# A head's factor of the hyperbolic distance moved from ScalarE's logarithm to a VectorE multiplication, and the six passes of a unit put in another order

## The chip, the cores and the metric

The kernel runs on one core of one Trainium2 chip. The metric is the time of one execution on the device in microseconds (us); lower is better. The core has four compute engines, each with its own instruction stream: TensorE (PE, matrix products), ScalarE (ACT, functions of elements), VectorE (DVE) and GpSimd (POOL). They wait for each other through semaphores. SyncE (SP) starts the DMA transfers.

## The reference

The input is 4 sequences of 2048 tokens with 256 channels. The reference computes a layer norm, an attention with 16 heads of 16 channels, a layer norm, a residual sum, and then a soft mixture of experts with the same frame around it. Six heads are ordinary softmax attention, six use normalised queries and keys, and four are hyperbolic. Only the hyperbolic ones matter here:

```python
inner = einsum(q, k) - tq * tk
arg = maximum(-curv * inner, 1.0 + 1e-07)
dis = sqrt(1.0 / curv) * arccosh(arg)        # curv: one number per head
scores = 1.0 / (eps + dis) + causal_bias
out = softmax(scores) @ v
```

The kernel computes arccosh(x) as ln(x + sqrt(x*x - 1)), a square root as exp(0.5 ln(..)), and a reciprocal as exp(-ln(..)), so that ScalarE needs only Ln and Exp.

## The kernel before

The program has three stages: `block_project` (projections and rotary factors, stored to DRAM), `block_attend` (all attention) and `block_experts`. Both the change and the prediction concern `block_attend`.

The work of a sequence is cut into units of 128 keys by up to 512 queries (`UNITS`, 40 a sequence). Of the 40 units, 24 lie fully below the diagonal, and 16 lie on it: 4 of each width 512, 384, 256 and 128 queries. The causal mask makes the last three narrower. So there are `NK` = 160 hyperbolic units, each of four heads: 112 of full width (96 off the diagonal, 16 on it), and 16 of each narrower width. The twelve other heads give 480 plain units, of which ScalarE does one exponential per half.

The order of all work is written out ahead, in `NSLOT` = 960 slots. In every slot ScalarE does one plain exponential (`exp_plain`, line 1093, two heads) and then, nearly always, one pass of a hyperbolic unit. `hyp_passes` deals out the passes: `PERIOD` lists six of them, so a unit takes six slots, and the passes of one unit are spread over more than one period. Each pass is one ScalarE instruction over all four heads (up to 128x2048), except `logdist`, which is four.

What a hyperbolic unit n goes through, with its lines:

- TensorE computes the four scores into two PSUM banks in turn, and VectorE clamps each into buffer `A` (task `take`, line 1263), four and three slots before the pass `log`. `A` has three places, so a unit's place is free again when the product with the values of unit n-3 is done.
- GpSimd squares `A` into `EH` in two halves of two heads (`square`, line 1152). `EH` has one place.
- ScalarE: `log` (line 1099) and `root` (line 1104) on `EH` give the square root.
- The root is added to `A`: heads 0 and 1 by VectorE (`add_root`, line 1217), heads 2 and 3 by GpSimd (`add_root`, line 1157).
- ScalarE: `dist` (line 1110) is the arccosh. `logdist` (lines 1112 to 1117) is the logarithm of factor times distance plus 1e-6. The factor `k["root"]`, one number per head, is given as the instruction's scale, which holds for a whole instruction; therefore four instructions, one per head. `inverse` (line 1122) is Exp(-x).
- GpSimd subtracts the row's largest score `M`, again in two halves (`subtract`, line 1167); for a unit on the diagonal it adds the mask after each half (line 1172).
- ScalarE: `values` (line 1127) is the last Exp, and TensorE multiplies by V (`values`, line 991).

GpSimd's stream for each n is: add the root of n-1, square n (two), subtract n-1 (two). An engine's stream is in order: a waiting instruction holds up all behind it.

Beside this, VectorE works off side tasks of which the largest part are the chunks: TensorE computes scores into the two side banks and VectorE reduces each to a row maximum (line 1251). TensorE's stream puts the scores of slot s+1, then the side tasks and products of slot s. `side_plan` spreads the chunks over the slots by estimated costs: a slot has a budget `SIDE_US`, from which the takes, the root's addition and other fixed tasks are deducted, and chunks of `CHUNK_US` fill what is left.

## Time and profile before

| what | value |
|---|---|
| median of 3 runs | 3925.6 us (3921.58 to 3932.16) |
| the profiled execution | 3932.84 us |
| its span, first to last instruction | 3931.0 us |
| ScalarE busy over the span | 2916.9 us, 74% |
| TensorE, VectorE, GpSimd busy | 2788.6, 2446.3, 1928.1 us |
| window 535 to 3195 us, which is the attention | ScalarE busy 2448.7 of 2660 us |

Busy time is the time in which an engine has an instruction in flight; waiting at a semaphore does not count, but an instruction that has started and is held up inside counts as busy. A chain ended by the last instruction of the program is of little use here, since all stages follow each other; what bounds the attention is to be read from the window of that stage.

### The profile page before, as it was taken

The numbers are of one execution on the slowest core, as the hardware profiler recorded it, in microseconds if no ns is written. First come the engines' busy times: TensorE is split into PE (matmuls) and PEld (weight loads), VectorE is DVE, ScalarE is ACT, GpSimd is POOL, SyncE is SP. The second block draws the span as 40 slices with busy tenths as digits, with TensorE's granted clock in tenths as the row PEclk, the third lists the DMA queues.
The fourth block names the chain that finished last, engine by engine and source line by source line (L and its number), as shares of the span: only waits on it lengthen the run. The fifth ranks groups of instructions, "written<-read, shape, count | busy, mean of one in ns | idle before, by whom it ended". The sixth has DMA issues, their size and how long they took to land. (4 is left out here: it accounts for less than half of the span.)

```text
span 3931.0 us, 46699 instructions
## 1 busy us (share of the span) xinstructions
PE 2788.6 (71%) x15484; PEld 1215.2 (31%) x15484; DVE 2446.3 (62%) x4599; ACT 2916.9 (74%) x3433; POOL 1928.1 (49%) x1242
## 2 busy tenths in 40 slices
PE   5666668778778777777777777878777654664746
PEld 3444432222223232212223221222222123553635
DVE  5777667777667677737677763767674216446364
ACT  4444459899997989899889999889989944233242
POOL 3444436566665656566556566556657721011010
PEclk8877778989998888879888987889898777776777
DMA  2344360201102220200402020040000031101000
GB/s 84 99 110 110 89 124 5 38 8 27 21 2 52 37 42 6 36 10 16 65 11 44 4 42 6 19 60 12 11 2 5 3 79 43 43 21 64 0 21 21
DMA packets 132034, 146.72 MB, mean 37 GB/s; under 512 B 47232, under 2 KB 116480, under 8 KB 131840
## 3 DMA queue, kind: packets, MB, share of 16 engines
q1 hardware_dynamic: 131840, 144.21, 17.3%
q8 instruction: 112, 1.84, 0.2%
q14 instruction: 82, 0.67, 0.1%
HBM read 91.76 MB, written 52.43 MB: 37 GB/s over the span
## 5 line engine op out<-in xcount | busy, mean ns | idle before, releaser
L1251 DVE TENSOR_REDUCE b_mxp<-b_side 128x1 f32<-128x512 f32 (+3 forms) x1600 | 901.9, 606 | 381.0 <-PE b_side L1010 197.7
L1167 POOL TENSOR_TENSOR b_A<-b_A,b_M 128x1024 f32<-128x1024 f32 (+3 forms) x320 | 646.1, 2031 | 633.3 <-ACT b_A L1122 601.5
L1093 ACT ACTIVATE b_E<-b_score 128x1024 f32<-128x1024 f32 x960 | 849.8, 885 | 124.1 <-PE b_score L971 70.6
L1152 POOL TENSOR_TENSOR b_EH<-b_A 128x1024 f32<-128x1024 f32 (+3 forms) x320 | 518.5, 1635 | 269.0 <-DVE b_A L1263 268.6
L991 PE MATMUL b_out<-b_E,b_V 128*17 128x512 f32 (+3 forms) x3840 | 534.7, 632 | 0.1
L1157 POOL TENSOR_TENSOR b_A<-b_A,b_EH 128x1024 f32<-128x1024 f32 (+3 forms) x160 | 406.5, 2540 | 110.9 <-ACT b_EH L1104 110.5
L1010 PE MATMUL b_side<-b_KS,b_QS 102*128 102x512 bf16 (+3 forms) x1040 | 358.8, 373 | 99.9 <-DVE b_mxp L1251 81.1
L1116 ACT ACTIVATE b_A<-b_A,k_eps_dis,k_root 128x512 f32<-128x512 f32 (+3 forms) x640 | 425.7, 739 | 0.0
L967 PE MATMUL b_score<-b_QS,b_KS 102*128 102x512 bf16 x960 | 307.0, 392 | 166.1 <-ACT b_E L1093 163.7
L1217 DVE TENSOR_TENSOR b_A<-b_A,b_EH 128x1024 f32<-128x1024 f32 (+3 forms) x160 | 217.5, 1359 | 328.9 <-ACT b_EH L1104 328.0
L1263 DVE TENSOR_SCALAR b_A<-b_side 128x512 f32<-128x512 f32 (+3 forms) x640 | 360.1, 603 | 45.8 <-PE b_side L1021 39.1
L967 PE MATMUL b_score<-k_QS,k_KS 102*128 102x512 bf16 x960 | 298.4, 383 | 105.7 <-ACT b_E L1093 97.0
L1459 POOL TENSOR_TENSOR c_XN<-c_XN,c_beta 128x256 f32 x64 | 50.9, 823 | 560.4 <-DVE c_XN L1531 560.4
L1110 ACT ACTIVATE b_A<-b_A 128x2048 f32<-128x2048 f32 (+3 forms) x160 | 264.3, 1652 | 46.0 <-POOL b_A L1157 25.3
L1127 ACT ACTIVATE b_A<-b_A 128x2048 f32<-128x2048 f32 (+3 forms) x160 | 264.8, 1655 | 40.6 <-POOL b_A L1172 39.9
L1099 ACT ACTIVATE b_EH<-b_EH,k_m_one 128x2048 f32<-128x2048 f32 (+3 forms) x160 | 278.5, 1741 | 0.0
L1104 ACT ACTIVATE b_EH<-b_EH 128x2048 f32<-128x2048 f32 (+3 forms) x160 | 264.4, 1653 | 0.3
L1122 ACT ACTIVATE b_A<-b_A 128x2048 f32<-128x2048 f32 (+3 forms) x160 | 263.2, 1645 | 0.0
L1010 PE MATMUL b_side<-k_KS,k_QS 102*128 102x512 bf16 (+3 forms) x560 | 196.5, 381 | 54.0 <-DVE b_mxp L1251 42.4
L1010 PEld LDWEIGHTS b_side<-b_KS,b_QS 102*128 102x128 bf16 x1040 | 100.8, 99 | 422.3 <-DVE b_mxp L1251 307.2
L967 PEld LDWEIGHTS b_score<-b_QS,b_KS 102*128 102x128 bf16 x960 | 82.5, 103 | 361.1 <-ACT b_E L1093 272.6
L411 POOL TENSOR_TENSOR a_QK<-a_T 128x256 f32<-128x256 f32 x64 | 58.2, 910 | 268.6 <-DVE a_T L489 268.6
(213 smaller groups left out, 4632.8 us busy)
## 6 DMA issues: line engine op xcount, KB each, us to landing
parts<-a_TS SPq DMA_DIRECT2D x32, 768.0 KB
k_QS<-parts SPq DMA_DIRECT2D x48, 256.0 KB
b_QS<-parts SPq DMA_DIRECT2D x48, 256.0 KB
v_dram<-a_V SPq DMA_DIRECT2D x16, 544.0 KB, 3.0
b_V<-v_dram SPq DMA_DIRECT2D x16, 544.0 KB, 3.8
a_X<-x SPq DMA_DIRECT2D x16, 512.0 KB, 7.5
y_dram<-b_YT SPq DMA_DIRECT2D x64, 128.0 KB, 2.0
c_Y<-y_dram SPq DMA_DIRECT2D x4, 2048.0 KB, 8.3
```

The costliest lines, as they stand in the source:

```text
L967: ins = t.matmul(score[half][:, x, c0:QT], KS[at][0:KROWS, h, kb * P:(kb + 1) * P], QS[at][0:KROWS, h, qt * QT + c0:(qt + 1) * QT], start= ...
L991: ins = t.matmul(obank[hyp][32 * h:32 * h + PW, c0:QT], V[:, v_at[b, g], kb, PW * h:PW * h + PW], probs[:, h, c0:QT], start=(kb == 0), sto ...
L1010: ins = t.matmul(out[:, 0:wide], QS[at][0:KROWS, h, q:q + P], KS[at][0:KROWS, h, c * QT:c * QT + wide], start=True, stop=not diag)
L1093: a.activation(E[:, n % 2, 2 * half:2 * half + 2, c0:QT], score[half][:, :, c0:QT], ACT.Exp).then_inc(e_ready, 1)
L1099: a.activation(x, x, ACT.Ln, bias=k["m_one"][:, :]).then_inc(ln1_done, 1)
L1116: ins = a.activation(x, x, ACT.Ln, bias=k["eps_dis"][:, :], scale=k["root"][:, h:h + 1])
L1127: a.activation(x, x, ACT.Exp).then_inc(x_ready, 1)
L1152: g.tensor_tensor(hyp_tile(EH, n, half), x, x, ALU.mult).then_inc(sq_done, 1)
L1157: g.tensor_tensor(x, x, hyp_tile(EH, n, 1), ALU.add).then_inc(sum_pool, 1)
L1167: ins = g.tensor_tensor(x, x, M[:, hh, c0:QT], ALU.subtract)
L1251: v.tensor_reduce(mxp[:, j * G + h, c:c + 1], src[:, 0:wide], AX_X, ALU.min if g == HYP_G else ALU.max).then_inc(side_free, 1)
L1263: v.tensor_scalar(A[:, u % 3, h, c0:QT], src[:, c0:QT], ARG_MIN, None, ALU.max).then_inc(side_free, 1)
```

## The change

`PERIOD` gets another order: `inverse` of the unit before stands between `root` and `dist`, and `values` of the unit before between `dist` and `logdist`. `logdist` becomes one instruction over four heads without a scale. VectorE has a new instruction `scale` over the whole unit (two operands in SBUF: `A`, and `k["root"]` repeated along the queries), in the slot after `dist`, ahead of that slot's side tasks. It waits for `dist`, and `logdist` waits for it. GpSimd's stream becomes: square n (two), add the root of n, subtract n-1 (two). The planner's slot budget goes from 2.1 to 2.35 us, and 1.5 us a unit are deducted from it for `scale`.

```diff
--- before.py
+++ after.py
@@ -55,15 +55,15 @@
 NSLOT = B * BSLOT
 NK = B * NU
 HYP_FIRST, HYP_LAST = 6, NSLOT - 2
-PERIOD = ("log", "root", "values", "dist", "logdist", "inverse")
+PERIOD = ("log", "root", "inverse", "dist", "values", "logdist")
 
 PACE = 2
 LOADING = {HYP_G: 40, MIX_G: 40, STD_G: 74}
 
 
 STEPS, TIGHT = (0, 2, 3, 5, 6, 8, 9), (0, 1, 2, 2, 3, 4, 5)
-SIDE_US, EARLY_US, EARLY = 2.1, 3.0, 6
-TAKE_US, ADD_US, CHUNK_US, MISC_US = 0.68, 1.1, 0.6, 0.69
+SIDE_US, EARLY_US, EARLY = 2.35, 3.0, 6
+TAKE_US, ADD_US, CHUNK_US, MISC_US, SCALE_US = 0.68, 1.1, 0.6, 0.69, 1.5
 
 
 def stack_rows():
@@ -92,8 +92,8 @@
 
 def hyp_passes():
 
-    order = [(what, n - 1 if what == "values" else n) for n in range(NK) for what in PERIOD]
-    order.append(("values", NK - 1))
+    order = [(what, n - 1 if what in ("inverse", "values") else n) for n in range(NK) for what in PERIOD]
+    order += [("inverse", NK - 1), ("values", NK - 1)]
     at, where = {}, {}
     for m, (what, n) in enumerate(order):
         s = HYP_FIRST + m * (HYP_LAST - HYP_FIRST) // (len(order) - 1)
@@ -117,6 +117,7 @@
             flow[s].append(("take", n, h))
             load[s] += TAKE_US
         load[where["root", n] + 1] += ADD_US
+        load[where["dist", n] + 1] += SCALE_US
     for b in range(B):
         for qt in range(NQT):
             n = b * NU + UNITS.index((qt, 0))
@@ -838,9 +839,9 @@
         storing = sem("storing")
         rz_ready, split_step, least_done, hyp_dve, hyp_act, mask_step = map(
             sem, ["rz_ready", "split_step", "least_done", "hyp_dve", "hyp_act", "mask_step"])
-        sq_done, ln1_done, root_done, sum_dve, sum_pool, ln2_done, ln3_done, rec_done, sub_done = map(
-            sem, ["sq_done", "ln1_done", "root_done", "sum_dve", "sum_pool", "ln2_done", "ln3_done", "rec_done",
-                  "sub_done"])
+        sq_done, ln1_done, root_done, sum_dve, sum_pool, ln2_done, scale_done, ln3_done, rec_done, sub_done = map(
+            sem, ["sq_done", "ln1_done", "root_done", "sum_dve", "sum_pool", "ln2_done", "scale_done", "ln3_done",
+                  "rec_done", "sub_done"])
 
         def hyp_unit(n):
 
@@ -1110,11 +1111,9 @@
                     a.activation(x, x, ACT.Ln).then_inc(ln2_done, 1)
 
                 def log_of_distance(n):
-                    act.wait_ge(ln2_done, n + 1)
-                    for h in range(G):
-                        x = A[:, n % 3, h, first_query(*UNITS[n % NU]):QT]
-                        ins = a.activation(x, x, ACT.Ln, bias=k["eps_dis"][:, :], scale=k["root"][:, h:h + 1])
-                    ins.then_inc(ln3_done, 1)
+                    x = hyp_tile(A, n)
+                    act.wait_ge(scale_done, n + 1)
+                    a.activation(x, x, ACT.Ln, bias=k["eps_dis"][:, :]).then_inc(ln3_done, 1)
 
                 def inverse(n):
                     x = hyp_tile(A, n)
@@ -1174,11 +1173,10 @@
                     ins.then_inc(sub_done, 1)
 
                 for n in range(NK + 1):
-                    if n:
-                        add_root(n - 1)
                     if n < NK:
                         square(n, 0)
                         square(n, 1)
+                        add_root(n)
                     if n:
                         subtract(n - 1, 0)
                         subtract(n - 1, 1)
@@ -1215,6 +1213,12 @@
                     dve.wait_ge(root_done, n + 1)
                     x = hyp_tile(A, n, 0)
                     v.tensor_tensor(x, x, hyp_tile(EH, n, 0), ALU.add).then_inc(sum_dve, 1)
+
+                def scale(n):
+                    x = hyp_tile(A, n)
+                    dve.wait_ge(ln2_done, n + 1)
+                    v.tensor_tensor(x, x, k["root"][:, :].unsqueeze(2).to_broadcast([P, *x.shape[1:]]),
+                                    ALU.mult).then_inc(scale_done, 1)
 
                 def split(b, g, qt, before):
 
@@ -1297,6 +1301,8 @@
                     for what, n in passes.get(s - 1, []):
                         if what == "root":
                             add_root(n)
+                        if what == "dist":
+                            scale(n)
                     for tile, end in enumerate(ends):
                         if end[0] == s:
                             evacuate(tile)
```

## Rows read from the trace of the kernel before

**Rows 1.** Window of the attention: length, busy time (instructions) by engine, clock, DMA.

```profile
535.00:3195.00 2660.00, 2043.03 (x11781) 654.40 (x11782) 1718.37 (x2943) 2448.70 (x2475) 1662.55 (x927) 0.87 0.14 24
```

**Rows 2.** ScalarE's waits in 535:3195: who <- for whom, us, times, longest.

```profile
ACT b_E L1093 <- PE b_score L971: 60.2, 48, 4.4
ACT b_E L1093 <- PE b_score L967: 52.7, 52, 5.2
ACT b_A L1127 <- POOL b_A L1172: 39.9, 34, 2.9
ACT b_A L1110 <- POOL b_A L1157: 25.3, 37, 2.3
ACT b_A L1110 <- DVE b_A L1217: 20.0, 26, 1.6
```

**Rows 3.** ScalarE groups in 535:3195: count | busy us, mean ns | idle before.

```profile
L1116 ACT ACTIVATE b_A<-b_A,k_eps_dis,k_root 128x512 f32<-128x512 f32 (+3 forms) x640 | 425.7, 739 | 0.0
L1099 ACT ACTIVATE b_EH<-b_EH,k_m_one 128x2048 f32<-128x2048 f32 (+3 forms) x160 | 278.5, 1741 | 0.0
```

**Rows 4.** ScalarE timeline, full-width unit: start us, duration us, line.

```profile
1519.08 1.91 ACT L1104 ACTIVATE b_EH<-b_EH 128x2048 f32<-128x2048 f32 x1
1520.88 1.02 ACT L1093 ACTIVATE b_E<-b_score 128x1024 f32<-128x1024 f32 x1
1521.78 1.91 ACT L1127 ACTIVATE b_A<-b_A 128x2048 f32<-128x2048 f32 x1
1523.58 1.03 ACT L1093 ACTIVATE b_E<-b_score 128x1024 f32<-128x1024 f32 x1
1524.57 1.91 ACT L1110 ACTIVATE b_A<-b_A 128x2048 f32<-128x2048 f32 x1
1526.38 1.00 ACT L1093 ACTIVATE b_E<-b_score 128x1024 f32<-128x1024 f32 x1
```

**Rows 5.** GpSimd timeline of full-width units; in brackets the idle before.

```profile
1503.67 2.35 POOL L1157 TENSOR_TENSOR b_A<-b_A,b_EH 128x1024 f32<-128x1024 f32 x1 [0.82 <-ACT b_EH L1104]
...
1515.56 4.68 POOL L1167 TENSOR_TENSOR b_A<-b_A,b_M 128x1024 f32<-128x1024 f32 x2 [2.64 <-ACT b_A L1122]
1521.07 3.41 POOL L1157 TENSOR_TENSOR b_A<-b_A,b_EH 128x1024 f32<-128x1024 f32 x1 [0.83 <-ACT b_EH L1104]
1524.44 3.74 POOL L1152 TENSOR_TENSOR b_EH<-b_A 128x1024 f32<-128x1024 f32 x2
```

**Rows 6.** GpSimd groups by shape, 500:3200: subtraction of narrower halves, and the mask.

```profile
L1172 POOL TENSOR_TENSOR b_A<-b_A,k_neg_up 128x256 f32<-128x256 f32 x128 | 102.5, 801 | 10.0
L1167 POOL TENSOR_TENSOR b_A<-b_A,b_M 128x768 f32<-128x768 f32 x32 | 58.1, 1815 | 93.4 <-ACT b_A L1122 93.4
L1167 POOL TENSOR_TENSOR b_A<-b_A,b_M 128x512 f32<-128x512 f32 x32 | 40.6, 1269 | 71.8 <-ACT b_A L1122 71.8
L1167 POOL TENSOR_TENSOR b_A<-b_A,b_M 128x256 f32<-128x256 f32 x32 | 23.3, 727 | 5.8 <-ACT b_A L1122 5.4
```

**Rows 7.** VectorE timeline beside rows 4: add, four takes, chunks.

```profile
1521.02 1.23 DVE L1217 TENSOR_TENSOR b_A<-b_A,b_EH 128x1024 f32<-128x1024 f32 x1 [0.33 <-ACT b_EH L1104]
1522.16 2.48 DVE L1263 TENSOR_SCALAR b_A<-b_side 128x512 f32<-128x512 f32 x4
...
1525.80 1.62 DVE L1251 TENSOR_REDUCE b_mxp<-b_side 128x1 f32<-128x256 f32 x3 [0.19 <-PE b_side L1014]
```

**Rows 8.** Two GpSimd subtractions back to back, and VectorE's small operations meanwhile.

```profile
1643.72 4.65 POOL L1167 TENSOR_TENSOR b_A<-b_A,b_M 128x1024 f32<-128x1024 f32 x2 [4.38 <-ACT b_A L1122]
...
1643.88 2.22 DVE L1235 TENSOR_TENSOR b_mres<-b_mrow,b_mparts 128x16 f32<-128x16 f32 x1
1646.14 2.28 DVE L1237 CAST b_mparts<-b_mres 128x16 bf16<-128x16 f32 x1
```

**Rows 9.** VectorE's waits at its root addition, 535:3195; and the page's chunk group.

```profile
DVE b_A L1217 <- ACT b_EH L1104: 328.0, 79, 14.1
...
L1251 DVE TENSOR_REDUCE b_mxp<-b_side 128x1 f32<-128x512 f32 (+3 forms) x1600 | 901.9, 606 | 381.0 <-PE b_side L1010 197.7
```

## The prediction

> **What bounds the kernel now.** I read the split of the span by windows first, then ScalarE's waits and its groups of instructions, then the timelines of the four engines over one full-width unit. The window of the attention shows ScalarE busy for 2448.7 of 2660 us, VectorE for 1718.4 and GpSimd for 1662.6 [rows 1]. So ScalarE bounds this stage, and its stream is a fixed list; the stage lasts as long as that list plus the waits in it. The waits are small: 112.9 us in all for scores of TensorE, 39.9 us before `values` for GpSimd's mask addition, 45.3 us before `dist` for the two root additions [rows 2]. With small rests the idle time is 2660 - 2449 = 211 us. Whatever shortens a pass of ScalarE shortens the stage, as long as its inputs are there in time; the question about this change is whether they are.
>
> **Part 1, four logarithms become one.** `logdist` is busy for 425.7 us in 640 instructions. The same function over four heads with a bias is `log`: 278.5 us in 160 [rows 3]. The new pass should cost that, so ScalarE's list loses 147 us, 0.92 us a unit. The bounds: nothing, if a four-head pass with the distance's data cost as much as four small ones, and some 160 us, if it went as fast as the passes without a bias (1.91 us in [rows 4]). I take 147, since the row of `log` has the same function, shape and kind of bias.
>
> **Part 2, the new order, walked through for a full-width unit off the diagonal.** Time zero is the end of `root`(n), 1519.08 + 1.91 = 1520.99 in [rows 4]. A plain exponential takes 0.90 us until the next instruction starts, a full pass 1.80 (starts 1520.88, 1521.78, 1523.58), and ScalarE begins the next one 0.1 us before the last ends. Under the new order: exponential at -0.1, `inverse`(n-1) from 0.8 to 2.7, exponential, `dist`(n) from 3.5 to 5.4, exponential from 5.3, and `values`(n-1) could start at 6.2.
>
> GpSimd adds the root first. Alone this takes 2.35 us; when VectorE adds its half at the same moment it takes 3.41 [rows 5]. The difference, 1.06 us, is the length of VectorE's addition: one of them stands still while the other runs, and after zero the pair is done at 3.5 whichever goes first. Only then do the two subtractions of n-1 start, 4.68 us [rows 5], and end at 8.2. ScalarE is there at 6.2, so it waits 2.0 us. Before the change the subtraction came three passes ahead of `values` instead of two and had GpSimd to itself, and only units with a mask waited [rows 2].
>
> There are 96 units off the diagonal: 96 x 2.0 = 192 us. For the 64 on the diagonal the subtraction includes two mask additions of 0.80: 2 x (2.34 + 0.80) = 6.3 us at full width, and with 1.82, 1.27 and 0.73 for a narrower half [rows 6] 5.2, 4.1 and 3.1 us. The passes of the narrower units I scale from 1.80 by width (1.35, 0.9, 0.45). The same walk gives waits of 3.35 us (n-1 of 512 columns with mask, n of 384), 2.7, 2.1, and 1.7 for the last (n-1 of 128, n full; most of it before `dist`, where the full additions are now awaited after a short `inverse`). Sixteen of each: 16 x 9.85 = 158 us. Part 2 alone is 350 us. Its bounds are 0, if ScalarE came to `values` 2 us later for other reasons everywhere, and about 410: where plain units are narrow, the three exponentials ahead of `values` are shorter than 0.90 us (by width, down to a quarter), and ScalarE arrives earlier, by some 0.4 us in the mean over all units.
>
> **Part 3, the multiplication on VectorE.** The trace has no such instruction. It handles 2048 elements where the root addition handles 1024 in 1.06 us, with two SBUF operands too, so 2.1 us alone at full width and 1.6, 1.1 and 0.55 at the others. That is 160 instructions and 292 us more on an engine with 1718 of 2660 us busy, so by its sum VectorE is no bound. The cost is where it falls. It may start at 5.5, when `dist` ends. VectorE has before it the add (ends 1.2 if it goes first), four takes (2.5 us [rows 7]) and about two chunks of 0.6 [rows 9] with gaps: it reaches `scale` between 3.7 and 6. GpSimd's first subtraction ends at 3.5 + 2.34 = 5.84 and the second would follow at once.
>
> What happens at such a boundary is seen in [rows 8]. GpSimd does two subtractions from 1643.72 in 4.65 us, thus with a boundary at about 1646.05. VectorE's operation on 16 columns waits 2.22 us, until 1646.10; the next one then waits 2.28 us, until the second subtraction ends. A waiting VectorE instruction got in between two queued GpSimd instructions. With 16 columns this costs GpSimd nothing; `scale` would push the second subtraction back by 2.1 us, and so `values` to a wait of 4.1. The Trainium skill (SBUF — State Buffer, "SBUF: two separate sides") calls the shared port pair an exclusive lock that whichever instruction starts first keeps to its end; taken alone for GpSimd's queued pair, it would let the second subtraction start first. By that reading the sum is that of the first rival below; the rows above, with VectorE's operation done 0.05 us behind the first subtraction, speak for the other.
>
> How often: VectorE was ahead of `root`'s end, and so waited, in 79 of 160 additions [rows 9]. It is the same engines with longer waits for ScalarE, so somewhat more after. If it is late, GpSimd adds first, VectorE at 2.4 to 3.5, and its takes and chunks last beyond 6: `scale` then waits until 8.2, runs to 10.3 ahead of the squares, which take 3.74 [rows 5] and end at 14.05 where `log`(n+1) could have started at 13.7, a wait of 0.4. Where there are no chunks it is always early. I take half of the units off the diagonal as hit: 48 x 2.1 + 48 x 0.4 = 120 us. A unit on the diagonal offers three boundaries instead of one; with nine of ten hit, 0.9 x 16 x (1.6 + 1.1 + 0.55 + 2.1) = 77 us. Part 3 is 197 us, between 38 (never hit) and 286 (always).
>
> **Part 4, the rest.** The new waits replace the 40 us that stood before `values`, and of the 113 us for scores I let two thirds go, 75 us, because TensorE and VectorE catch up while ScalarE stands at `values` (bounds 0 and all). The last unit's passes reach two slots further: 2 x 2.7 = 5 us. The planner's budget, 6 x 2.35 - 1.5, leaves chunks as much room per unit as 6 x 2.1, so I cost it at nothing; its cover is VectorE's slack, and if that goes, a period cannot be shorter than VectorE's work, near 20 us in stretches dense with chunks, which is inside Part 3's upper bound. The new product's place in `A` is free two slots later, still two slots ahead of the take that needs it: nothing. SyncE's loads wait for later slots and are hidden as before.
>
> **Sum.** -147 + 350 + 197 - 40 - 75 + 5 = +290 us on the profiled 3932.8 gives 4223. That execution lies 7 us above the median of 3925.6, so I forecast 4215 us, 7.4% slower.
>
> **Rivals.** First, never between: GpSimd's queued instruction keeps its turn, or VectorE is always late. For it: the rule quoted, and the 81 additions at which VectorE was not waiting. Against: [rows 8]. Time: -147 + 350 + 38 - 40 - 75 + 5 = +131, 4057 us. Second, always between: for it, the chunk-free stretches and a VectorE that gains lead while ScalarE waits; against, the 1600 chunks. Then -147 + 350 + 286 - 110 + 5 = +384, 4310 us. Third, faster: the subtraction ends before ScalarE needs it, at the one place between `inverse` and `values`. It decides from the point at which ScalarE reaches `values` 8.2 us after `root` or later; then only the 147 us are left, 3779 us. For it: all four engines feed one another, and the old waits of 211 us may be absorbed. Against: 2 us a unit are missing, and those old waits average 1.3. Fourth, the waits come to the 0.92 us a unit that the logarithm saves: no change, 3925.
>
> **Chances.** Forecast 0.50, first rival 0.22, second 0.20, faster 0.05, no change 0.03. A measurement of this kernel cannot tell a difference under 0.3% from none; so faster 0.05, same 0.03, slower 0.92. The range for 8 in 10 goes from just under the first rival to about the second: 4040 to 4310.
>
> **What would show it.** Right: ScalarE's `logdist` at about 1.74 us mean and 279 us busy; its largest wait in the attention the one before `values` for GpSimd's subtraction, two to four us each, over nearly all units; GpSimd's idle time before the subtraction nearly gone; second halves of the subtraction, or their first, lasting up to 4.4 us; `scale` at 2.1 alone and up to 4.4 us. Wrong: `values` without a wait, or a large wait before `logdist` or for scores instead, or subtractions that never exceed 2.4 us.

## The result, and the profile after

The changed kernel takes 4288.7 us, the median of 4 runs (4283.45 to 4291.52), against 3925.5 for the kernel before; the ratio is 1.092 (95% interval 1.090 to 1.094). The profiled execution took 4283.45 us with a span of 4281.5. The forecast was 4215 us in a range of 4040 to 4310. So the direction held, and the loss was 363 us where 290 were forecast. The mechanism held for the new order. For the multiplication the total came out near for other waits than the forecast ones, as the step by step account below shows.

The attention's window, to be laid beside [rows 1]. It is cut at the same 535 us and is 349.7 us longer. The stage itself, from its first plain exponential to the end of the last `values`, runs from 521.49 to 3192.80 us before and from 514.54 to 3543.95 us after: it is 358 us longer, and the stage ahead of it ended 7 us earlier (in the other runs its end scatters in the same way, with first exponentials between 512.6 and 521.6 us). The profiled executions differ by 350.6 us. So the change lies in this stage.

```profile
535.00:3544.70 3009.70, 2164.79 (x11743) 679.91 (x11743) 2131.50 (x3088) 2330.44 (x1993) 1916.75 (x926) 0.82 0.13 21
```

ScalarE's busy time fell by 118 us, from 2448.7 to 2330.4, and its idle time rose by 468, from 211 to 679. (The logarithm alone gave 147.5 us. Instructions that follow each other at once overlap by 0.1 us, and one that starts after a wait does not, which would explain a busy time that fell by less. That is argued from the starts in the timeline, not measured apart.) What the idle time is, from the waits of ScalarE in this window (us, times, longest), to be laid beside [rows 2]:

```profile
ACT b_A L1126 <- POOL b_A L1166: 199.6, 81, 4.4
ACT b_A L1126 <- POOL b_A L1171: 134.2, 52, 7.0
ACT b_E L1094 <- PE b_score L968: 92.6, 93, 2.8
ACT b_A L1111 <- DVE b_A L1215: 89.6, 68, 5.2
ACT b_A L1116 <- DVE b_A L1220: 63.9, 41, 4.3
ACT b_E L1094 <- PE b_score L972: 61.4, 61, 2.3
ACT b_EH L1100 <- POOL b_EH L1151: 18.6, 26, 1.3
```

| ScalarE waits before | before, us | after, us | difference | forecast |
|---|---|---|---|---|
| `values` (L1127, after L1126) | 40 | 334 | +294 | about +465 |
| a plain exponential, for scores | 113 | 154 | +41 | -75 |
| `dist` | 45 | 96 | +51 | at most +27 |
| `logdist` | 0 | 64 | +64 | 0 |
| `log` | 0 | 19 | +19 | +19 |

TensorE's granted clock over the window fell from 0.87 to 0.82, and its busy time rose from 2043 to 2165 us. How much of the 41 us for scores comes with that is not shown. It is not the clock alone: the run order_only below had 0.82 too, and only 71 us of these waits.

The four groups of the page that show the engines' side (count | busy us, mean ns | idle before):

```profile
L1166 POOL TENSOR_TENSOR b_A<-b_A,b_M 128x1024 f32<-128x1024 f32 (+3 forms) x320 | 767.5, 2410 | 155.3 <-ACT b_A L1121 148.9
L1151 POOL TENSOR_TENSOR b_EH<-b_A 128x1024 f32<-128x1024 f32 (+3 forms) x320 | 685.6, 2160 | 44.8 <-DVE b_A L1267 44.8
L1220 DVE TENSOR_TENSOR b_A<-b_A,k_root 128x2048 f32<-128x2048 f32 (+3 forms) x160 | 421.5, 2634 | 34.3 <-ACT b_A L1111 34.1
L1116 ACT ACTIVATE b_A<-b_A,k_eps_dis 128x2048 f32<-128x2048 f32 (+3 forms) x160 | 278.2, 1739 | 64.0 <-DVE b_A L1220 63.9
```

GpSimd's halves of the subtraction went from 2031 to 2410 ns in the mean and its squares from 1635 to 2160; both only got longer because they are held up inside. Its idle time before the subtraction fell from 633 to 155 us, and it is now the engine that ScalarE waits for there. GpSimd is not short of time for all that: its idle time before the root addition rose from 111 to 915 us. The multiplication averages 2634 ns. The one logarithm costs 278.2 us, as Part 1 of the prediction took it from the row of `log`.

The two cases of the walk stand in the timeline almost as written. First a unit in which VectorE was early (ScalarE's rows, then GpSimd's, then VectorE's; start us, duration us):

```profile
1826.20 1.91 ACT L1111 ACTIVATE b_A<-b_A 128x2048 f32<-128x2048 f32 x1
1832.82 1.91 ACT L1126 ACTIVATE b_A<-b_A 128x2048 f32<-128x2048 f32 x1 [3.80 <-POOL b_A L1166]
...
1826.06 6.74 POOL L1166 TENSOR_TENSOR b_A<-b_A,b_M 128x1024 f32<-128x1024 f32 x2
...
1828.14 2.45 DVE L1220 TENSOR_TENSOR b_A<-b_A,k_root 128x2048 f32<-128x2048 f32 x1 [1.87 <-ACT b_A L1111]
```

`dist` ended at 1828.11. VectorE began the multiplication at 1828.14, was held until GpSimd's first half was done (about 1828.4), went ahead of the second half and held that up: two subtractions that take 4.68 us back to back in [rows 5] took 6.74. `values` waited 3.80 us. The next subtraction pair starts at 1846.48, 20.42 us later; six slots of 2.7 us and the walk's wait of 4.1 us make 20.3. Then one in which VectorE was late:

```profile
1664.71 1.91 ACT L1126 ACTIVATE b_A<-b_A 128x2048 f32<-128x2048 f32 x1 [1.72 <-POOL b_A L1166]
...
1656.70 2.35 POOL L1156 TENSOR_TENSOR b_A<-b_A,b_EH 128x1024 f32<-128x1024 f32 x1 [4.82 <-ACT b_EH L1105]
1659.42 5.26 POOL L1166 TENSOR_TENSOR b_A<-b_A,b_M 128x1024 f32<-128x1024 f32 x2 [0.36 <-ACT b_A L1121]
1664.63 5.80 POOL L1151 TENSOR_TENSOR b_EH<-b_A 128x1024 f32<-128x1024 f32 x2
...
1658.66 1.48 DVE L1215 TENSOR_TENSOR b_A<-b_A,b_EH 128x1024 f32<-128x1024 f32 x1
1663.05 3.77 DVE L1220 TENSOR_TENSOR b_A<-b_A,k_root 128x2048 f32<-128x2048 f32 x1
```

`root` ended at 1656.63, but VectorE came to its addition only at 1658.66. It got its turn behind GpSimd's addition and kept the subtraction back by some 0.6 us (5.26 instead of 4.68). The multiplication waited from 1663.05 for the end of the second subtraction and then stood before the squares, which took 5.80 instead of 3.74. `values` waited 1.72 us. Of the 96 pairs of subtractions off the diagonal, 24 lasted 6.7 us or more, 64 between 4.75 and 6.5, and 8 were undisturbed. The run no_mult below, without any multiplication, has 55 pairs between 4.75 and 6.5 and none above: the middle group is largely the work of VectorE's root addition.

### The profile page after: what moved, and what is told of

Read it like the earlier page. It is cut to its first block and busy times, and to the rows that moved or that the text cites. A ratio compares the mean times of both kernels' runs of the same rounds, so it can differ in the third digit from the quotient of the medians.

```text
span 4281.5 us, 46379 instructions
## 1 busy us (share of the span) xinstructions
PE 2909.5 (68%) x15484; PEld 1239.4 (29%) x15484; DVE 2866.1 (67%) x4759; ACT 2800.3 (65%) x2953; POOL 2184.3 (51%) x1242
## 5 line engine op out<-in xcount | busy, mean ns | idle before, releaser
L1166 POOL TENSOR_TENSOR b_A<-b_A,b_M 128x1024 f32<-128x1024 f32 (+3 forms) x320 | 767.5, 2410 | 155.3 <-ACT b_A L1121 148.9
L1156 POOL TENSOR_TENSOR b_A<-b_A,b_EH 128x1024 f32<-128x1024 f32 (+3 forms) x160 | 356.6, 2229 | 915.0 <-ACT b_EH L1105 915.0
L1151 POOL TENSOR_TENSOR b_EH<-b_A 128x1024 f32<-128x1024 f32 (+3 forms) x320 | 685.6, 2160 | 44.8 <-DVE b_A L1267 44.8
L992 PE MATMUL b_out<-b_E,b_V 128*17 128x512 f32 (+3 forms) x3840 | 556.5, 655 | 0.4 <-issue 0.4
L1011 PE MATMUL b_side<-b_KS,b_QS 102*128 102x512 bf16 (+3 forms) x1040 | 400.8, 416 | 197.9 <-DVE b_mxp L1255 154.9
L1126 ACT ACTIVATE b_A<-b_A 128x2048 f32<-128x2048 f32 (+3 forms) x160 | 264.4, 1653 | 334.1 <-POOL b_A L1166 199.6
L1220 DVE TENSOR_TENSOR b_A<-b_A,k_root 128x2048 f32<-128x2048 f32 (+3 forms) x160 | 421.5, 2634 | 34.3 <-ACT b_A L1111 34.1
L1215 DVE TENSOR_TENSOR b_A<-b_A,b_EH 128x1024 f32<-128x1024 f32 (+3 forms) x160 | 255.1, 1594 | 230.8 <-ACT b_EH L1105 230.7
L1116 ACT ACTIVATE b_A<-b_A,k_eps_dis 128x2048 f32<-128x2048 f32 (+3 forms) x160 | 278.2, 1739 | 64.0 <-DVE b_A L1220 63.9
L1100 ACT ACTIVATE b_EH<-b_EH,k_m_one 128x2048 f32<-128x2048 f32 (+3 forms) x160 | 278.5, 1741 | 22.2 <-POOL b_EH L1151 18.6
L1011 PE MATMUL b_side<-k_KS,k_QS 102*128 102x512 bf16 (+3 forms) x560 | 216.5, 418 | 101.3 <-DVE b_mxp L1255 80.3
L992 PE MATMUL b_out<-b_A,b_V 128*17 128x512 f32 (+3 forms) x1280 | 202.0, 708 | 1.9 <-ACT b_A L1126 1.9
```

What stands on the lines that cost most here:

```text
L992: ins = t.matmul(obank[hyp][32 * h:32 * h + PW, c0:QT], V[:, v_at[b, g], kb, PW * h:PW * h + PW], probs[:, h, c0:QT], start=(kb == 0), sto ...
L1011: ins = t.matmul(out[:, 0:wide], QS[at][0:KROWS, h, q:q + P], KS[at][0:KROWS, h, c * QT:c * QT + wide], start=True, stop=not diag)
L1100: a.activation(x, x, ACT.Ln, bias=k["m_one"][:, :]).then_inc(ln1_done, 1)
L1116: a.activation(x, x, ACT.Ln, bias=k["eps_dis"][:, :]).then_inc(ln3_done, 1)
L1151: g.tensor_tensor(hyp_tile(EH, n, half), x, x, ALU.mult).then_inc(sq_done, 1)
L1156: g.tensor_tensor(x, x, hyp_tile(EH, n, 1), ALU.add).then_inc(sum_pool, 1)
```

## The experiments

Every kernel was run beside the kernel before on the same chip; the changes in us are against that kernel's median in the same comparison (3917 to 3924).

| kernel | median us | ratio, 95% interval | change us |
|---|---|---|---|
| one_log | 3840.3 | 0.980 (0.977 to 0.982) | -77 |
| order_only | 4157.9 | 1.061 (1.059 to 1.063) | +241 |
| no_mult | 4055.6 | 1.036 (1.033 to 1.039) | +138 |
| reduce_instead | 4123.9 | 1.054 (1.051 to 1.056) | +207 |
| four_scalars | 4441.5 | 1.132 (1.129 to 1.135) | +517 |
| whole_subtract | 4272.0 | 1.089 (1.085 to 1.093) | +348 |
| old_order_mult | 4240.6 | 1.081 (1.077 to 1.084) | +316 |
| fused_subtract | 4060.7 | 1.035 (1.032 to 1.038) | +136 |
| budget_only | 3982.0 | 1.017 (1.015 to 1.018) | +65 |
| changed_half_reduce | 4206.3 | 1.074 (1.072 to 1.076) | +289 |
| before_half_reduce | 3870.0 | 0.988 (0.987 to 0.990) | -47 |
| fused_no_budget | 4150.8 | 1.060 (1.058 to 1.061) | +234 |

### The parts one by one

**one_log**: the kernel before, with one logarithm.

```diff
-                    for h in range(G):
-                        x = A[:, n % 3, h, first_query(*UNITS[n % NU]):QT]
-                        ins = a.activation(x, x, ACT.Ln, bias=k["eps_dis"][:, :], scale=k["root"][:, h:h + 1])
-                    ins.then_inc(ln3_done, 1)
+                    x = hyp_tile(A, n)
+                    a.activation(x, x, ACT.Ln, bias=k["eps_dis"][:, :]).then_inc(ln3_done, 1)
```

> The kernel before with `logdist` as one instruction over four heads without the factor; nothing else changed, and the factor of a head is left out of the computation. Theory (Part 1 is worth its 147 us as long as GpSimd's work fits): 3775 to 3795 us, waits before `values` and `dist` at about 85 us as before. Rival (another engine stands just behind ScalarE, so the pass is worth little in any order): 3880 us or more, with the waits for scores grown by about 100 us.

Measured: 3840.3 us, 77 less. It lies between the two expected ranges. ScalarE's waits for scores:

```profile
ACT b_E L1093 <- PE b_score L967: 95.1, 91, 5.3
ACT b_E L1093 <- PE b_score L971: 77.1, 72, 4.4
```

They sum to 172 us where [rows 2] have 113. So 59 of the 147 us went straight back into waits for scores: a faster ScalarE meets TensorE, whose stream also waits for VectorE to empty the side banks. (The run before_half_reduce below bears this out: with half of the reductions' columns left out, the waits for scores fall from 113 to 63 us.) In the old order the logarithm is worth about half of its busy time.

**order_only**: the new order, with the planner's new budget and its deduction.

```diff
-                    act.wait_ge(scale_done, n + 1)
-                    a.activation(x, x, ACT.Ln, bias=k["eps_dis"][:, :]).then_inc(ln3_done, 1)
+                    act.wait_ge(ln2_done, n + 1)
+                    for h in range(G):
+                        x = A[:, n % 3, h, first_query(*UNITS[n % NU]):QT]
+                        ins = a.activation(x, x, ACT.Ln, bias=k["eps_dis"][:, :], scale=k["root"][:, h:h + 1])
+                    ins.then_inc(ln3_done, 1)
...
-                        if what == "dist":
-                            scale(n)
```

> The changed kernel with the four per-head logarithms of before and without the multiplication on VectorE: the new order and the new slot budget alone. Theory (the order takes the time of one pass from between `inverse` and `values`, 2.0 us a full unit): 4150 to 4210 us, with 270 to 330 us of waits before `values`. Rival (the order is harmless by itself, the multiplication makes the waits): 3925 to 3990 us.

Measured: 4157.9 us, 241 more, inside the theory's range. ScalarE's waits before `values` and for scores:

```profile
ACT b_A L1128 <- POOL b_A L1168: 169.7, 92, 2.7
ACT b_A L1128 <- POOL b_A L1173: 114.1, 53, 5.6
ACT b_E L1094 <- PE b_score L972: 39.1, 36, 3.9
ACT b_E L1094 <- PE b_score L968: 31.8, 40, 3.2
```

Before `values` 284 us, for scores 71. Here the waits for scores did fall, by 42 us: ScalarE's standing at `values` lets TensorE catch up, as Part 4 said. But the next run shows that this holds only while ScalarE keeps its slower logarithm.

**no_mult**: the changed kernel without the multiplication.

```diff
-                    act.wait_ge(scale_done, n + 1)
+                    act.wait_ge(ln2_done, n + 1)
...
-                        if what == "dist":
-                            scale(n)
```

> The changed kernel without the multiplication on VectorE: the new order and one logarithm, the factor left out of the computation. Theory: order_only less 147 us, so 4010 to 4060 us, waits before `values` about 300 us; then the multiplication accounts for the other 230 to 280 us of the change. Rival: at most 3850 us, if the order is harmless.

Measured: 4055.6 us, 102 less than order_only. Against the kernel before it is +138 us where the changed kernel is +363, so the multiplication costs 225 us here (233 between the medians themselves, whose comparisons differ by 8 us in the kernel before). ScalarE's waits:

```profile
ACT b_A L1126 <- POOL b_A L1166: 160.9, 87, 2.6
ACT b_A L1126 <- POOL b_A L1171: 111.6, 52, 5.6
ACT b_A L1111 <- DVE b_A L1215: 69.7, 59, 5.2
ACT b_E L1094 <- PE b_score L972: 57.0, 59, 4.0
ACT b_E L1094 <- PE b_score L968: 56.0, 62, 2.8
```

273 us before `values` with no multiplication on VectorE. This is the order with the root additions, 1.7 us a unit. The waits for scores are back at 113 us, as in the kernel before, though VectorE has nothing new to do. And VectorE's lead is already gone; this is its wait at the root addition, to be laid beside [rows 9]:

```profile
DVE b_A L1215 <- ACT b_EH L1105: 267.4, 44, 15.9
```

### What the multiplication costs

ScalarE's waits in no_mult and in the changed kernel, all in us:

| wait before | no_mult | changed | difference | forecast for Part 3 |
|---|---|---|---|---|
| `values`, off the diagonal | 161 | 200 | +39 | +101 |
| `values`, on the diagonal | 112 | 134 | +23 | +77 |
| `logdist` | 0 | 64 | +64 | 0 |
| a plain exponential, for scores | 113 | 154 | +41 | 0 |
| `dist` | 79 | 96 | +17 | 0 |
| `log` | 2 | 19 | +17 | +19 |

These make 200 of the 225 us.

**reduce_instead**: the same length on VectorE with one SBUF operand, into a small tile that nobody reads.

```diff
-                    v.tensor_tensor(x, x, k["root"][:, :].unsqueeze(2).to_broadcast([P, *x.shape[1:]]),
-                                    ALU.mult).then_inc(scale_done, 1)
+                    v.tensor_reduce(junk[:, :], x, AX_X, ALU.max).then_inc(scale_done, 1)
```

> The changed kernel with the multiplication replaced by a reduction on VectorE over the same 128x2048 elements into a tile that nobody reads: about the same length alone (2.1 us), same place, same semaphores, but one SBUF operand; the factor is left out of the computation. If the multiplication costs by holding off GpSimd and being held off by it, this comes near no_mult, 4040 to 4110 us, with subtractions of at most 2.4 us. If it costs by occupying VectorE (late takes and chunks, late scores), it comes near the changed kernel, 4230 to 4290 us.

Measured: 4123.9 us, 14 above the first range and far from the second. GpSimd's subtraction and squares, and the reduction itself:

```profile
L1167 POOL TENSOR_TENSOR b_A<-b_A,b_M 128x1024 f32<-128x1024 f32 (+3 forms) x320 | 702.7, 2208 | 126.0 <-ACT b_A L1122 120.1 <-DVE b_M L1278 4.6 <-DVE b_mxp L1255 0.3
L1152 POOL TENSOR_TENSOR b_EH<-b_A 128x1024 f32<-128x1024 f32 (+3 forms) x320 | 517.4, 1636 | 39.6 <-DVE b_A L1267 39.6
...
L1221 DVE TENSOR_REDUCE b_junk<-b_A 128x4 f32<-128x2048 f32 (+3 forms) x160 | 313.3, 1958 | 39.3 <-ACT b_A L1112 39.1
```

The squares are back at 1636 ns and the subtraction at 2208, both as in no_mult (1635 and 2207; the root addition still falls into the subtraction there). The reduction averages 1958 ns where the multiplication has 2634. At full width it takes 2.27 to 2.29 us in all 112 cases; the shortest multiplication takes 2.28 us, the longest 4.24. So both are equally long alone, and the reduction is never held up. Of the 225 us, 69 come with two microseconds of VectorE in this place (+207 against +138), and 156 with what this operation does to GpSimd and GpSimd to it (+363 against +207). The reduction also writes next to nothing, so the run does not tell whether the second operand or the full-size output makes the difference. It was not tried to give the multiplication its operands otherwise than in SBUF, since all PSUM banks are taken.

**four_scalars**: four instructions with a per-partition scalar.

```diff
-                    v.tensor_tensor(x, x, k["root"][:, :].unsqueeze(2).to_broadcast([P, *x.shape[1:]]),
-                                    ALU.mult).then_inc(scale_done, 1)
+                    for h in range(G):
+                        ins = v.tensor_scalar(x[:, h, :], x[:, h, :], k["root"][:, h:h + 1], None, ALU.mult)
+                    ins.then_inc(scale_done, 1)
```

> The changed kernel with the multiplication as four instructions of VectorE (128x512, the head's factor as a per-partition scalar operand) in place of one with two SBUF tensors. no_mult stands 233 us under the changed kernel. If the four together are shorter than 2.1 us at full width, the cost shrinks with the length: at 1.3 us about 4180 to 4220 us, GpSimd still held off, in shorter pieces. If a second SBUF tensor operand is what holds GpSimd off and these do not, its subtractions stay at 2.4 us and the time is 4100 to 4130 us, as reduce_instead. Rival: four instructions wait for GpSimd four times, 4290 us or more.

Measured: 4441.5 us, the rival. VectorE's four multiplications of one unit, GpSimd's work beside them, and the group over the run:

```profile
1692.87 6.09 DVE L1221 TENSOR_SCALAR b_A<-b_A,k_root 128x512 f32<-128x512 f32 x4
...
1688.75 5.46 POOL L1166 TENSOR_TENSOR b_A<-b_A,b_M 128x1024 f32<-128x1024 f32 x2 [1.11 <-ACT b_A L1121]
1694.16 4.12 POOL L1151 TENSOR_TENSOR b_EH<-b_A 128x1024 f32<-128x1024 f32 x2
...
L1221 DVE TENSOR_SCALAR b_A<-b_A,k_root 128x512 f32<-128x512 f32 (+3 forms) x640 | 736.5, 1210 | 31.2 <-ACT b_A L1111 31.0
```

Four instructions took 6.09 us in this unit and 1.21 us each in the mean, while GpSimd's work was only some tenths of a microsecond longer (5.46 for the pair instead of 4.68, 4.12 for the squares instead of 3.74). Alone, one of them takes 0.47 us at full width, so four would take 1.9. The single ones in this unit lasted 1.63, 2.11, 2.11 and 0.47 us: three of the four waited, each for an instruction of GpSimd. (Over the run 191 of the 448 full-width ones stayed below 0.7 us.) On ScalarE's side the waits before `values` fell from 334 to 253 us, those before `logdist` rose from 64 to 239 and those for scores from 154 to 227. A single tensor operand in SBUF, then, does not by itself keep a VectorE instruction out of GpSimd's way: this one reads and writes SBUF with one tensor and one scalar per partition and was held up, while the reduction was not. Splitting did harm here, since the wait of each part does not depend on its length.

**whole_subtract**: no boundary between the halves.

```diff
+                    if kb < JB * qt:
+                        if half == 0:
+                            x = hyp_tile(A, n)
+                            g.tensor_tensor(x, x, M[:, :, c0:QT], ALU.subtract).then_inc(sub_done, 2)
+                        return
```

> The changed kernel with GpSimd's two subtractions of a unit off the diagonal as one instruction over four heads, so that the multiplication has no boundary to come in at. If coming in between is what costs (the waits before `values` are 334 us in the changed kernel and 272 us in no_mult), the time falls by 30 to 60 us, to 4230 to 4260 us. If the multiplication's own waiting counts as much (it then waits up to 4.7 us with all of VectorE's stream behind it), the gain is taken back in waits before `logdist` and for scores: 4280 to 4330 us.

Measured: 4272.0 us, 17 less than the changed kernel by the medians, with overlapping intervals of the ratios (1.085 to 1.093, 1.090 to 1.094): no clear gain. Three of ScalarE's waits, and the groups of the multiplication and of the whole subtraction:

```profile
ACT b_A L1126 <- POOL b_A L1168: 136.9, 80, 2.5
ACT b_A L1126 <- POOL b_A L1176: 136.3, 53, 7.0
ACT b_A L1111 <- DVE b_A L1220: 124.8, 69, 5.4
...
L1225 DVE TENSOR_TENSOR b_A<-b_A,k_root 128x2048 f32<-128x2048 f32 (+3 forms) x160 | 473.3, 2958 | 33.1 <-ACT b_A L1111 32.9
L1168 POOL TENSOR_TENSOR b_A<-b_A,b_M 128x2048 f32<-128x2048 f32 x96 | 465.8, 4852 | 55.7 <-ACT b_A L1121 54.8 <-DVE b_mxp L1260 0.9
```

Off the diagonal the wait before `values` fell from 200 us in the changed kernel to 137, which is even below no_mult's 161. Presumably, without a boundary, no root addition comes in between either; that is argued, not shown. On the diagonal, where the halves were left as they were, it stayed (136 against 134, no_mult 112). So both together make 273 us, as in no_mult, but of other parts. But the multiplication now averages 2958 ns instead of 2634, and the wait before `dist` rose from 90 to 125: most of what is gained at one place is given back at another.

**old_order_mult**: the order of before, with the multiplication.

```diff
-PERIOD = ("log", "root", "inverse", "dist", "values", "logdist")
+PERIOD = ("log", "root", "values", "dist", "logdist", "inverse")
...
                 for n in range(NK + 1):
+                    if n:
+                        add_root(n - 1)
                     if n < NK:
                         square(n, 0)
                         square(n, 1)
-                        add_root(n)
```

> The order of passes and of GpSimd's stream as before, but with the multiplication on VectorE and one logarithm; slot budgets as in the changed kernel. `logdist` now follows `dist` by one exponential (0.9 us) while the multiplication takes 2.1 us at full width and may first wait for GpSimd's squares. Theory: a wait before `logdist` of 1.2 to 2.5 us in nearly every unit, 190 to 350 us, on one_log's 3840 us and some 60 us of VectorE's occupancy: 4090 to 4250 us, less than the changed kernel, as the new order costs more than it hides. Rival (the order is what makes the multiplication bearable): 4290 us or more.

Measured: 4240.6 us, 48 less than the changed kernel and within the theory's range. The one wait that is new:

```profile
ACT b_A L1116 <- DVE b_A L1221: 500.2, 160, 8.6
```

500 us, 3.1 a unit, as nothing but one exponential lies over the multiplication. The new order removes 436 of these 500 us and pays for it with 293 us more before `values` (334 against 41), 52 before `dist`, 73 for scores and 19 before `log`: it moves the wait from one place to four.

The four runs with one logarithm also give the balance. In the old order the multiplication costs 393 us (from -77 to +316), in the new one 225 (from +138 to +363), 168 us less. The new order itself costs 215 us (from -77 to +138). The difference, 47 us, is what the changed kernel is slower than old_order_mult. (The 393 and the 215 both contain the planner's new budget and deduction, since one_log has the old ones.)

### VectorE's load and the planner

**budget_only**:

```diff
-SIDE_US, EARLY_US, EARLY = 2.1, 3.0, 6
+SIDE_US, EARLY_US, EARLY = 2.35, 3.0, 6
```

> The kernel before with the slot budget of 2.35 us in place of 2.1 and nothing else: chunks of a row's maximum come in denser stretches. Theory (Part 4 costed the planner's new budget at nothing, but before the multiplication is deducted it packs more): within 15 us of before, 3910 to 3940 us. Rival: the denser stretches make ScalarE wait for scores, 3945 us or more, and the budget is a part of what order_only and no_mult lost.

Measured: 3982.0 us, 65 more, the rival. Waits for scores:

```profile
ACT b_E L1093 <- PE b_score L967: 88.2, 87, 5.5
ACT b_E L1093 <- PE b_score L971: 73.8, 70, 3.5
```

162 instead of 113 us. The number decides how dense VectorE's chunks come; that the denser stretches make the waits is argued from this. In the changed kernel 1.5 us a unit are deducted again, so this 65 is no term of the change's sum. The prediction's cost of nothing for the budget rested on an equal room per unit. No run has the changed kernel with the old planner, so what the budget costs there stays open.

**changed_half_reduce** and **before_half_reduce**: the same edit on both kernels.

```diff
-                        v.tensor_reduce(mxp[:, j * G + h, c:c + 1], src[:, 0:wide], AX_X,
+                        v.tensor_reduce(mxp[:, j * G + h, c:c + 1], src[:, 0:wide // 2], AX_X,
```

> The changed kernel with every chunk's reduction on VectorE over the first half of its columns (the maximum over the other half is left out), which takes some 250 to 350 us of work off VectorE and nothing else. If VectorE's lateness is why the waits before `dist` (90 us), before `logdist` (64 us) and for scores (154 us) came out above the forecast, they fall by more than half, VectorE reaches the multiplication earlier, GpSimd's subtraction is interrupted more often and the waits before `values` rise from 334 towards 450 us: 4170 to 4230 us in all. Rival (these waits come with the order and the port, not with VectorE's load): 4270 us or more.

> The kernel before with the same halved reductions (the maximum over the other half of the columns is left out). It says what VectorE's load is worth where ScalarE bounds: the waits for scores of 113 us fall to some 50 us, 3850 to 3885 us. If it falls as far as the changed kernel does with the same edit, the load is no part of what the change cost.

Measured: 4206.3 and 3870.0 us. On the changed kernel the edit gives 74 us (from 363 above before to 289), on the kernel before 47. ScalarE's waits in the changed one:

```profile
ACT b_A L1126 <- POOL b_A L1166: 232.3, 90, 4.4
ACT b_A L1126 <- POOL b_A L1171: 162.4, 56, 7.0
ACT b_E L1094 <- PE b_score L968: 50.7, 56, 2.8
ACT b_A L1111 <- DVE b_A L1215: 49.7, 40, 5.2
ACT b_A L1116 <- DVE b_A L1220: 44.3, 31, 4.3
ACT b_E L1094 <- PE b_score L972: 31.4, 36, 1.7
```

Before `values` 395 us instead of 334, for scores 82 instead of 154, before `dist` 50 instead of 90, before `logdist` 44 instead of 64. Of the 96 pairs 34 instead of 24 were hit. This is the trade that the expectation describes: a VectorE that is early interrupts GpSimd, and one that is late keeps back the additions, the logarithm and the scores. The expected fall "by more than half" was too much for each of the three. On the kernel before, the waits for scores fell from 113 to 63 us. Both kernels gain, the changed one by some 27 us more; so much of the change goes with the part of VectorE's load that this edit takes away.

**fused_subtract** and **fused_no_budget**: an attempt to use the one logarithm without a pass on VectorE ahead of it. The factor goes into the subtraction, which VectorE does in GpSimd's place; the order is that of before. The new instructions, without the rest of the edit:

```diff
+                    for h in range(G):
+                        x = A[:, n % 3, h, c0:QT]
+                        ins = v.scalar_tensor_tensor(out=x, in0=x, scalar=k["iroot"][:, h:h + 1],
+                                                     in1=M[:, h, c0:QT], op0=ALU.mult, op1=ALU.subtract)
+                    ins.then_inc(sub_done, 1)
```

> The kernel before in its order, one logarithm without the factor, and the factor applied behind `inverse`: VectorE computes x / c - M of a unit in four instructions (one per head, multiply and subtract), so GpSimd keeps only the squares, half of the root additions and the masks; 2.35 us slot budget, 1.5 us a unit deducted. 1e-6 is added before the factor instead of behind it. Between `inverse` and `values` lie 6.4 us, and VectorE needs about 2.4 at full width. Theory: the waits before `values` vanish and ScalarE's 147 us show as far as in one_log (77 us) and a little more: 3800 to 3870 us. Rival: VectorE, with some 320 us more, becomes the bound in the stretches dense with chunks: 3930 us or more, with waits for scores above 250 us.

> fused_subtract with the planner's slot budget of before (2.1 us) and nothing deducted for the fused subtraction: chunks are spread more evenly, but also into the slot of the fused subtraction. If bunching of the chunks is what makes ScalarE wait for scores there (255 us), 3940 to 4020 us. If it is the sum of VectorE's work, within 30 us of 4061.

Measured: 4060.7 us, the rival, and 4150.8 us, in neither of the two ranges. ScalarE's waits in fused_subtract:

```profile
ACT b_E L1096 <- PE b_score L970: 162.2, 134, 3.7
ACT b_A L1131 <- POOL b_A L1170: 98.2, 51, 3.1
ACT b_E L1096 <- PE b_score L974: 92.7, 79, 3.6
ACT b_A L1131 <- DVE b_A L1225: 62.3, 24, 3.8
```

In a quiet stretch it works as meant: four instructions in 2.74 us and no wait before `values`. But 255 us are waited for scores and 161 before `values`, where VectorE or the mask addition behind it comes late. GpSimd is busy for only 977 of the 2790 us of the attention, and its free time does not help. With the planner of before (a budget of 2.1 us, nothing deducted) it is 90 us worse. It may be that the deduction kept chunks out of a slot that was already full; that is not shown, as the budget changed with it. No version was found that beats the kernel before with the factor applied; one_log, which leaves it out, marks what there is to win: 77 us.

## Why the prediction came out as it did, step by step

- **Part 1, the logarithm.** The size of the pass was right to 0.3 us (278.2 against 278.5). Its worth was mis-sized: the sum took all 147 us, and the runs show 77 in the old order and 102 in the new, the rest returning as waits for scores. This step accounts for 45 of the 73 us by which the forecast was short, and Part 3 for the other 28.
- **Part 2, the order.** The step that it rests on held: one pass fewer between `inverse` and `values` makes ScalarE wait for the subtraction in most units (145 waits in order_only). Its terms with those of Part 4 (350 - 40 - 75 + 5) come to +240 us, and order_only measured +241. The closeness is luck, as two errors cancel: the waits before `values` are 284 us instead of at least 323 (350 less at most 27 put before `dist`), and the waits for scores fell by 42 instead of 75. Before `dist` the wait rose by 23 us, as forecast.
- **Part 3, the multiplication.** 197 us forecast, 225 measured, and most of it for other reasons, so that the size is largely luck. The multiplication alone takes 2.28 us at full width, not 2.1. The mechanism at the boundary was right: a waiting multiplication goes in between two queued subtractions, and the pair then takes 2.0 us longer. The failed term is how often. It was put at half of the units off the diagonal, and it was 24 of 96. Before `values` the multiplication so cost 61 us where 178 were forecast. The walk's step that failed is that VectorE would be ahead of `root` "somewhat more" often than in 79 of 160 units. It was ahead in 32:

```profile
DVE b_A L1215 <- ACT b_EH L1105: 230.7, 32, 12.5
```

  The multiplication's own length is the smaller cause of this. With the new order and no multiplication the count had already fallen to 56 (order_only) and 44 (no_mult). In the old order it is 61 without (one_log) and 62 with the multiplication (old_order_mult), and the new budget alone gives 58 (budget_only). So most of the lead goes with the new order, its planner and the shorter logarithm; how it divides among them is open. What the sum left out is what VectorE's multiplication does when it is late: 64 us before `logdist`, 41 for scores and 17 before `dist`, none of which had a term. The 17 us before `log` were forecast (19). The rule from the Trainium skill weighed there (SBUF — State Buffer, "SBUF: two separate sides"), an exclusive lock that is held for a whole instruction, agrees with the 6.7 us pairs and the 5.80 us squares. The reading of it by which GpSimd's queued second half keeps its turn does not agree with the 24 pairs.
- **Part 4, the rest.** "Two thirds of the waits for scores go" failed: they rose by 41 us. They went down in order_only, to 71 us, and stayed at 113 in no_mult, where ScalarE has the short logarithm and VectorE still nothing new to do; the multiplication brings the 41 on top. With half of the reductions left out in the changed kernel, 82 us are left. "The budget costs nothing" rested on no row; alone, without the deduction that goes with it in the changed kernel, it costs 65 us.
- **The rivals.** The first (never between, 4057 us) is refuted by the 24 pairs. The second (always, 4310 us) is near the measured time, but not by its mechanism. The third and fourth (faster, no change) are refuted by the 334 us before `values`. That the time stayed within the range is in part luck. A unit is delayed either by an interruption (20.4 us) or by a late VectorE (18.5 us from `values` to `values`, 1646.17 to 1664.71, plus waits elsewhere), and the sum priced the second at 0.4 us only.
- **Slips in its arithmetic.** The multiplication's 292 us are 287 by the lengths given, and the second rival's sum takes off 110 us where the others take 115. Neither moves the outcome.

What stays open: the 156 us of contention are not split between GpSimd's squares held up, its subtraction held up and VectorE's own waiting; whole_subtract shows only that one largely replaces another. Nor is the order's cost split from that of the planner's new budget, or the clock's part in the waits for scores shown.

## What to carry to other kernels

Before a pass is moved from a bounding engine, walk one period with every engine's in-order stream and ask which wait ends last after the move: here the new order took one pass from between `inverse` and `values`, and 1.7 us a unit of missing cover cost more than the saved instructions (273 us of waits against 147 us of busy time). Count a saved microsecond at the bounding engine only as far as the next engine has slack; a third to a half of it was worth nothing here. Where VectorE works on SBUF beside a busy GpSimd, cost the operation by its wait for a GpSimd instruction and by what it delays. Here one long operation was better than four short ones (+363 against +517 us).

## What the runs showed of the hardware

- A VectorE instruction that waits for GpSimd gets in between two GpSimd instructions that are already queued: 24 pairs of 6.7 us instead of 4.68.
- A VectorE multiplication by a per-partition scalar from SBUF to SBUF (128x512, f32) waits for GpSimd too, and several in a row can each wait: 0.47 us alone, 1.21 us in the mean over all widths, 6.09 us for four in one unit. A reduction over 128x2048 from SBUF does not wait and holds nothing up: 2.27 to 2.29 us in all 112 cases, and GpSimd's squares stay at 1636 ns.
- Four ScalarE instructions over 128x512 (with bias and scale, 2.92 us together) cost 0.92 us more than one over 128x2048 (with bias, 2.00 us), about 0.3 us for each additional instruction, at the same total of elements.
